# Third attention layer of a graph network: the two clipped distances from the running maximum move from VectorE to ScalarE

## What was changed

Before, VectorE writes the distance (`shifted`, one buffer) and then both clipped distances (`diff`), the second with its sign turned; ScalarE takes one exponential of the pair. After, VectorE writes the distance alone, into one of two buffers, and ScalarE makes both clipped distances as ReLU(-d) and ReLU(d) ahead of the exponential, which now has the scale -1. VectorE's first step waits for the clipped distances of two chunks before where it waited for those of one chunk before.

```diff
-        shifted = sb1("shifted", [heads, CH])
+        shifted = sb("shifted", [heads, CH], slots=NEAR)
...
                 def exponentials(c, u, turn):
+                    now = u % NEAR
+                    act.wait_ge(gapped.sem, gapped.at(c))
+                    act.wait_ge(exped.sem, exped.at(c - NEAR))
+                    act.activation(diff[now][:, 1, :], shifted[now][:], ACT.Relu, scale=-1.0).then_inc(diffed.sem, 1)
+                    act.activation(diff[now][:, 0, :], shifted[now][:], ACT.Relu).then_inc(diffed.sem, 1)
                     act.wait_ge(diffed.sem, diffed.at(c))
                     act.wait_ge(summed.sem, summed.at(c - NEAR))
                     act.wait_ge(ran.sem, ran.at(c - NEAR))
-                    act.activation(expo[u % NEAR][:], diff[u % NEAR][:], ACT.Exp).then_inc(exped.sem, 1)
+                    act.activation(expo[now][:], diff[now][:], ACT.Exp, scale=-1.0).then_inc(exped.sem, 1)
...
                 def exponents(c, u, turn):
                     now, before = u % NEAR, (u - 1) % NEAR
                     dve.wait_ge(scored.sem, scored.at(c))
-                    dve.wait_ge(diffed.sem, diffed.at(c - 1))
+                    dve.wait_ge(diffed.sem, diffed.at(c - NEAR))
...
                     dve.wait_ge(maxed.sem, maxed.at(c))
-                    dve.tensor_tensor(shifted[:], score_ps[0:heads, :], top_m[now][:, 0:CH], ALU.subtract).then_inc(gapped.sem, 1)
-                    dve.wait_ge(gapped.sem, gapped.at(c))
-                    dve.wait_ge(exped.sem, exped.at(c - NEAR))
-                    dve.tensor_scalar(diff[now][:, 1, :], shifted[:], 0.0, None, ALU.min).then_inc(diffed.sem, 1)
-                    dve.tensor_scalar(diff[now][:, 0, :], shifted[:], -1.0, 0.0, ALU.mult, ALU.min).then_inc(diffed.sem, 1)
+                    dve.tensor_tensor(shifted[now][:], score_ps[0:heads, :], top_m[now][:, 0:CH], ALU.subtract).then_inc(gapped.sem, 1)
```

More of the change, by code:

```diff
@@ L2024, in _ @@
             def _(act):
-                for t in (in_T, slighted, exped, elu_e, lowered, rooted, normed):
+                for t in (in_T, slighted, diffed, exped, elu_e, lowered, rooted, normed):
                     t.open(act)
@@ L2076, in _ @@
             def _(dve):
-                for t in (leaky, maxed, gapped, diffed, summed, parted, ran, inverted, divided, raised, fused, stat_ok, aggregated,
+                for t in (leaky, maxed, gapped, summed, parted, ran, inverted, divided, raised, fused, stat_ok, aggregated,
                           scaled):
```

## What the kernel has to compute

```python
def _L2_gnn_ref(x, edge_index, W, att):
    Wh = (x @ W.T).reshape(n, H, C)                      # H, C = 4, 64
    e_src = jnp.einsum('ehc,hc->eh', Wh[src], att[:, :C])
    e_dst = jnp.einsum('ehc,hc->eh', Wh[dst], att[:, C:])
    e = jax.nn.leaky_relu(e_src + e_dst, negative_slope=0.2)
    e_max = jax.ops.segment_max(e, dst, num_segments=n)
    e_exp = jnp.exp(e - e_max[dst])
    denom = jax.ops.segment_sum(e_exp, dst, num_segments=n)
    alpha = e_exp / (denom[dst] + 1e-16)
    agg = jax.ops.segment_sum(alpha[:, :, None] * Wh[src], dst, num_segments=n)
    return jax.nn.elu(agg.reshape(n, H * C))
...
x = _layernorm(x + _L2_gnn_ref(x, edge_index, L2_gnn_W, L2_gnn_att), axis=-1)
```

## The kernel as it stood

| | before |
|---|---|
| median time | 5850.76 us |
| profiled execution's own time / its span | 5866.89 / 5865.2 us |
| busy TensorE / VectorE / ScalarE / GpSimd | 4544.7 (77%) / 4405.7 (75%) / 3091.2 (53%) / 3441.0 (59%) us |
| granted TensorE clock over the span | 0.895 |
| first and last clipping of a distance | 3807.6 and 4547.1 us |

### One profiled run, no edit

One profiled execution on the slowest core, in us unless ns is written; L12 is line 12 of the kernel. 1 busy time (PEld: TensorE's weight loads), 2 busy tenths in 40 slices (PEclk: granted clock), 3 DMA queues, 4 the chain that ended last, 5 costly groups with the idle time before them and its releaser, 6 DMA issues. The chain is left out here.

```text
span 5865.2 us, 87500 instructions
## 1 busy us (share of the span) xinstructions
PE 4544.7 (77%) x20630; PEld 3027.7 (52%) x20630; DVE 4405.7 (75%) x10655; ACT 3091.2 (53%) x6197; POOL 3441.0 (59%) x3345
## 2 busy tenths in 40 slices
PE   7899969999979978667844777577777488887665
PEld 2455534444468867556744323233334377776555
DVE  8899947666657744794466999799988576767999
ACT  7688823333347733222300788657666334554777
POOL 0577747777710057676676777577777576776000
PEclk9999979999989989668977998899888799999787
DMA  0575255555579967676777899766555476665998
GB/s 9 157 190 142 44 132 154 152 153 146 150 273 362 365 206 227 191 226 194 217 206 219 289 325 319 252 174 168 157 156 151 134 226 211 225 220 195 341 344 302
DMA packets 605684, 1217.38 MB, mean 208 GB/s; under 512 B 177844, under 2 KB 399942, under 8 KB 605540
## 3 DMA queue, kind: packets, MB, share of 16 engines
q1 hardware_dynamic: 272020, 523.89, 30.2%
q0 software_dynamic: 153568, 313.14, 19.4%
q10 hardware_dynamic: 179952, 378.73, 17.5%
HBM read 804.63 MB, written 483.60 MB: 220 GB/s over the span
## 5 line engine op out<-in xcount | busy, mean ns | idle before, releaser
L1553 POOL DMA_INDIRECT node_g<-sums,node_idx x782 | 786.9, 1006 | 299.8 <-issue 238.7
L951 DVE TENSOR_TENSOR_SCAN hyp_acc<-hyp_keep,hyp_acc,hyp_turn 128x512 f32<-128x512 bf16 x392 | 480.0, 1266 | 380.7 <-PE hyp_turn L907 374.2
L888 POOL DMA_INDIRECT hyp_rows<-sums,hyp_meta x588 | 591.3, 1006 | 247.7 <-issue 167.3
L907 PE MATMUL hyp_turn<-ident,hyp_rows 128*128 128x128 f32 x1568 | 277.1, 334 | 296.6 <-DMA hyp_rows<-sums,hyp_meta 235.6
L888 POOL DMA_INDIRECT hyp_rows<-nodes,hyp_meta x196 | 197.2, 1006 | 522.8 <-DMA hyp_keep<-keep_dst 466.2
L1582 PE MATMUL node_y<-wT_W_root,node_x_T 128*128 128x256 f32 x1564 | 361.9, 389 | 67.5 <-DVE node_res L1731 59.4
L907 PEld LDWEIGHTS hyp_turn<-ident,hyp_rows 128*128 128x128 f32 x1568 | 223.5, 172 | 357.6 <-DMA hyp_rows<-sums,hyp_meta 237.7
L1027 ACT ACTIVATE hyp_res<-hyp_row,hyp_meta 128x256 f32<-128x256 f32 x392 | 164.3, 470 | 391.0 <-PE hyp_row L920 391.0
L1731 DVE TENSOR_TENSOR node_res<-node_y,node_g 128x512 f32<-128x512 f32 x359 | 231.4, 684 | 181.0 <-DMA node_g<-sums,node_idx 144.1
L920 PE MATMUL hyp_row<-w_W,hyp_acc 128*128 128x256 f32 x1568 | 361.9, 385 | 0.0
L1582 PEld LDWEIGHTS node_y<-wT_W_root,node_x_T 128*128 128x128 f32 x1564 | 297.5, 194 | 119.1 <-DVE node_res L1731 69.8
(11 more groups left out here) (423 smaller groups left out, 13231.2 us busy)
## 6 DMA issues: line engine op xcount, KB each, us to landing
sums<-hyp_res ACTq DMA_DIRECT2D x196, 512.0 KB
nodes<-node_res ACTq DMA_DIRECT2D x130, 768.0 KB, 4.4
node_x<-nodes SPq DMA_DIRECT2D x130, 768.0 KB
att_spread<-expo SPq DMA_DIRECT2D x392, 128.0 KB
gat_spread<-expo SPq DMA_DIRECT2D x196, 256.0 KB, 5.1
delta<-fill_rows SPq DMA_DIRECT2D x65, 768.0 KB
node_x<-in_x_dram SPq DMA_DIRECT2D x65, 768.0 KB
node_g<-delta SPq DMA_DIRECT2D x65, 768.0 KB
```

Source lines behind the costliest of these rows:

```text
L888: pool.indirect_dma_start(out=rows[u][:, t, :], out_offset=None, in_=table, in_offset=bass.IndirectOffsetOnAxis(ap=meta[u][:, IDX + t:IDX ...
L907: ins = pe.transpose(turn_ps[u % WB][:, h, t * P:(t + 1) * P], rows[u][:, t, h * P:(h + 1) * P], k.ident[:])
L951: dve.tensor_tensor_scan(acc[u][:, h, :], keep[u][:], turn_ps[u % WB][:, h, :], acc[(u - 1) % SL][:, h, CH - 1:CH], ALU.mult, ALU.add).the ...
L1553: pool.indirect_dma_start(out=g_in[u][0:parts, j, :], out_offset=None, in_=sums, in_offset=bass.IndirectOffsetOnAxis(ap=idx[u][0:parts, j: ...
```

## Forecast, written ahead of the run

The prediction took GpSimd to bound the third layer's attention up to its last gather; 5850.8 - 5 (scatter issues) + 1 (drain) = 5847 us, 8 times in 10 between 5834 and 5860 us.

## Timing with the edit

The edit hardly moved the run time (+0.35%).

| | before | after |
|---|---|---|
| median time | 5854.32 us (10 runs) | 5875.66 us (10 runs) |
| lowest to highest | 5850.21 to 5865.62 us | 5871.76 to 5883.95 us |
| ratio of the times | | 1.0035 (95% interval 1.0026 to 1.0044) |
| profiled execution's own time / span | 5866.89 / 5865.2 us | 5880.28 / 5878.6 us |
| busy VectorE / ScalarE / GpSimd | 4405.7 / 3091.2 / 3441.0 us | 4372.4 / 3138.0 / 3464.2 us |

The change made the kernel 21 us slower; the interval puts the loss between 15 and 26 us. In the two profiled executions the stage of the change grew by 25.8 us. Its start lay 11.4 us earlier in the execution after, and what follows the stage took 1267.5 and 1266.5 us. So the spans alone (13.4 us apart) show less than the stage does, and the stage is compared by its own length.

The account below looks back on a forecast made before the run.

Parts of the forecast that it names:

- GpSimd bounds the stage; VectorE is second.: Third layer's attention, 4100 to 4400 us: GpSimd fills 299 of 300 us with its issue gaps, VectorE 268.
- The 41 us taken from VectorE buy nothing.: Two VectorE operations of 415 ns leave each of 49 chunks; the 41 us become idle time while GpSimd sets the pace.
- The two ReLUs fit into ScalarE's idle time.: ScalarE, busy 191 of 300 us, has room for two ReLUs: 1.16 us a chunk, 57 us in all.
- The one scatter issue a chunk that overlaps the two removed operations: GpSimd scatter issue taking 1.10 us where its neighbour takes 1.00; if the operations stretch it, 5 us come back.
- The drain after the last gather: After the last gather, the exponential's chain is 0.33 us longer while VectorE has less to do: 1 us either way.
- The strongest way to the slower side: ReLUs ahead of the ELU's exponential make scatters wait in half the chunks: 30 us lost, near 5875 us; slower by over 0.3%: 0.06.
- The longer gather issues: GpSimd's gather issues have longer stretches of unseen cause; another phase of VectorE could take some away; no size given.

## Review

### Why the prediction was wrong

The main cause of the 21 us: without VectorE's two clipping operations, a GpSimd DMA issue starts about 0.28 us into VectorE's scan of the denominators, which reads two operands from SBUF, and is held until the scan has ended (it ends 0.8 us behind it). It takes 1.8 us instead of 1.0. Issues of over 1.25 us at this scan grew from 5 to 45 in 49 chunks, and GpSimd's time for its 588 issues grew by 26.6 us (618.1 to 644.7 us) in a stage that GpSimd paces. With that scan's second operand taken from PSUM, which makes its denominators wrong, the changed kernel took 5855.8 us, as the kernel before does (5854.3 us). With the scan as it is, but VectorE's inversion moved ahead of it so that it starts 0.35 us later, the changed kernel took 5858.8 us.

- *GpSimd bounds the stage; VectorE is second.* Right. In the changed kernel too its operations and their issue gaps fill 299 of 300 us, and the stage grew by 25.8 us as its issues grew by 26.6.
- *The 41 us taken from VectorE buy nothing.* Right. Its busy time fell from 268.41 to 242.29 us between 4100 and 4400 us of the span, and without ScalarE's added work too the kernel was as slow (5877.6 us). With the scan's operand from PSUM in both, the kernel with the clipping on VectorE took 5851.6 us and the one without 5855.8 us.
- *The two ReLUs fit into ScalarE's idle time.* Right. They took 612 ns each, not 580, 60 us over the stage. With the clipping put back on VectorE beside them the kernel took 5857.3 us, 3 us more than the kernel before, which the interval does not tell from nothing.
- *The one scatter issue a chunk that overlaps the two removed operations: "if they stretch it, 49 x 0.1 us = 5 us come back."* This is the step that failed. It saw that an issue started over the clipping and took 1.10 instead of 1.00 us, and priced the removal as if nothing would take the clipping's place. The gain itself was over-sized too: the 45 issues that started over the clippings carried 2.7 us in all above 1.00 us each, not 5. And what took the clipping's place was the next instruction, a scan three times as long (1.27 against 0.41 us) that also holds an issue. The term was -5 us; at the scan and the clipping together it measured +20.4 us (23.1 less 2.7), with another 5.9 us at the ELU's last addition. The row that would have told it stood 1.4 us further on in the same timeline of the kernel before: the next issue began 0.90 us into the scan and took 1.16 us, and ended 0.8 us beyond the scan's end.
- *The drain after the last gather, 1 us either way.* Right: from the end of the last gather issue to the end of the last scatter issue it took 70.7 us before and 70.6 us after.
- *The strongest way to the slower side: the ReLUs delay the ELU's exponential, rounds get longer, scatters wait, 5875 us.* The time was hit by luck, the mechanism was not. VectorE's waits for that exponential did grow (35.7 to 72.6 us), but the waits of the scatters for their normalized rows fell from 19.6 to 17.3 us. The waits grew mostly because VectorE had less to do ahead of them: with the ReLUs left out they were still 64.8 us, and with the clipping back beside the ReLUs 36.8 us.
- *The longer gather issues "whose cause I don't see".* These are the same hold, at the ELU's last addition: before the change 20 issues of over 1.25 us started in it, 18 of them gathers. A cause that is not known for the engine that sets the pace should have widened the range, which ended at 5860 us.

What stays open: why the holds at the addition went from 13.5 to 19.4 us. They were 14.3 us with neither clipping nor ReLUs and 25.5 us with the scan's operand from PSUM, so they seem to depend on where GpSimd stands when ScalarE releases the addition, but no run sets that alone. Also open is whether the 11.4 us by which the stage began earlier in the profiled execution after is more than scatter between executions. In the runs with edits it began between 3770.4 and 3780.7 us, and the code ahead of it is the same.

### What to carry to other kernels

Where GpSimd issues indirect DMAs back to back and sets the pace, VectorE's instructions with two SBUF operands are part of its cost: what counts is where in them an issue starts. An estimate from the 0.8 to 0.9 us by which a held issue outlasts the instruction here and the 1.0 us of an issue that is not held: a hold costs what is left of the instruction at the issue's start, less 0.1 to 0.2 us. Before taking an instruction off VectorE there, look in the timeline at what will slide into its place, and whether that holds an issue longer. Two remedies worked here: one operand of the long scan in PSUM (shown with wrong denominators; what it takes to have the right operand there was not measured), and an order of steps in which the issue starts just ahead of the scan: one step moved gave 17 us back.

### What the runs showed of the hardware that was not expected

- An indirect DMA issue of 1.0 us that starts while VectorE runs a 4x512 scan with both operands in SBUF ended 0.80 us after the scan. The scan touches 4 partitions only, and the hold is as complete as that of the 128x1024 addition (0.87 us after its end). With one operand of the same scan in PSUM there was no hold (0.98 us).
- An issue that started ahead of the scan, even by 0.10 us, was not held (0.98 us), and the scan was not lengthened either: it took 1.21 us, as 44 of the 49 scans did in the kernel with the inversion ahead of it.
- Within the first instants of the VectorE instruction either can come first. Over the seven kernels, seven issues that started 0.00 to 0.04 us into the ELU's last addition took 0.98 to 1.01 us, and the addition took 1.25 to 1.30 us where it usually takes 1.21 to 1.23; others that started 0.03 us into it were held and took 2.06 us. So where the issue wins, VectorE loses less than 0.1 us, and where VectorE wins, the issue loses up to 1.1 us.
- An issue over the 0.41 us clipping (one tensor operand, in SBUF, 512 elements a partition) took 1.10 us and ended 0.86 us after the first clipping's end. By that distance it was held by the first and not by the second, which began before the issue ended and took its usual 0.41 us. The Trainium skill, "SBUF — State Buffer", section "Who interferes with whom", names `tensor_scalar` among the operations that can contend with GpSimd, in modes that use both port pairs and when the operands meet their conditions; the hold on the issue agrees with it.
- The holds set GpSimd's cadence anew, and so two engines that do not wait for each other directly kept a steady phase: in the kernel after, 25 of the 45 held issues started 0.25 to 0.29 us into the scan. A shift of 0.35 us in one engine's order moved the kernel by 0.3%.
